# A new plan of slots in a pipelined convolution, attention and experts kernel

## What was changed

A slot is one of the 64 groups of a step. The eight parts of the convolution's first half move from slots 3 to 10 to slots 4 to 11, and the tail's second output transpose from slot 11 to slot 3; the pairs in TOGETHER follow. One expert moves from slot 46 to 47, and the experts' biases from slots 47 and 49 to 46 and 49. On VectorE the values of the second heads are placed in slot 8 instead of 12, those of the first in slot 38 instead of 57, the second half of the group means is done in slot 62 instead of 56, and some cosine parts, token moments and normalisations move by one or two slots. GpSimd mixes two more blocks before it makes the group's reciprocal deviation. No instruction is added or removed, and no size changes.

```diff
--- before.py
+++ after.py
@@ -74,8 +74,8 @@
 
     jobs = [(0, "tail", "expert", 7, 1)]
     jobs += [(1 + n, "finish", "combine", 1, n) for n in range(2)]
-    jobs += [(3 + n, "conv", "conv", 0, n) for n in range(8)]
-    jobs += [(11, "tail", "image", 1, 0)]
+    jobs += [(4 + n, "conv", "conv", 0, n) for n in range(8)]
+    jobs += [(3, "tail", "image", 1, 0)]
     jobs += [(12, "finish", "features", 0, 0)]
     jobs += [(13 + 8 * i + j, "finish", "hidden", i, j) for i in range(2) for j in range(CHUNKS)]
     jobs += [(17 + 8 * i + n, "finish", "project", i, n) for i in range(2) for n in range(4)]
@@ -85,9 +85,9 @@
     jobs += [(39 + i, "conv", "tokens", i, 0) for i in range(2)]
     jobs += [(41 + i, "keys", "key", i, 0) for i in range(2)]
     jobs += [(45, "finish", "turn_gates", 0, 0)]
-    jobs += [(47 + 2 * i, "finish", "expert_bias", i, 0) for i in range(2)]
+    jobs += [(46 + 3 * i, "finish", "expert_bias", i, 0) for i in range(2)]
     jobs += [(at, "finish", "expert", n // 2, n % 2)
-             for n, at in enumerate((43, 44, 46, 48, 52, 53, 54, 55, 56, 57, 58, 59, 61, 62, 63))]
+             for n, at in enumerate((43, 44, 47, 48, 52, 53, 54, 55, 56, 57, 58, 59, 61, 62, 63))]
     jobs += [(50 + n, "attend", "combine", 0, n) for n in range(2)]
     jobs += [(60, "finish", "image", 0, 0)]
     return sorted(jobs, key=lambda job: job[0])
@@ -95,7 +95,7 @@
 
 JOBS = schedule()
 
-TOGETHER = (1, 3, 5, 7, 9, 17, 19, 25, 27, 29, 32, 34, 50)
+TOGETHER = (1, 4, 6, 8, 10, 17, 19, 25, 27, 29, 32, 34, 50)
 
 IN_PARTS = ("conv", "combine", "project")
 CONV_PARTS = ((0, 4, 7, 11, 14, 18, 21, 24, 27), (0, 4, 8, 12, 16, 20, 24, 27))
@@ -745,14 +745,16 @@
                     mix(base, where, 3)
                 if "attend" in stages:
                     layer_rstd(1, step, 0)
+                if "finish" in stages:
+                    mix(base, where, 4)
+                    mix(base, where, 5)
                 if "pre" in stages:
                     pool.wait_ge(group_stats_ready, pre + 1)
                     link(nc.gpsimd.tensor_tensor(group_rstd[:, 0:1], group_stats[:, 1, 0:1], eps[:, 0:1], ALU.add))
                     nc.gpsimd.tensor_tensor(group_rstd[:, 1:2], group_rstd[:, 0:1], minus_half[:, 0:1],
                                             ALU.pow).then_inc(group_rstd_ready, 1)
                 if "finish" in stages:
-                    for blk in range(4, 7):
-                        mix(base, where, blk)
+                    mix(base, where, 6)
                 pool.sem_clear(pool_step)
 
             step_program(START[0][0], START[0][0] % UNROLL, START[0][1])
@@ -1099,7 +1101,7 @@
 
                 for group in range(GROUPS):
                     if "attend" in stages:
-                        if group == 12:
+                        if group == 8:
                             place_values(1, step, 0)
                         if group == 48:
                             divide_sums(step, 0)
@@ -1155,7 +1157,7 @@
                         if group == 37:
                             made("turn_tokens", 0, 0)
                             split_normed3(0)
-                        if group == 51:
+                        if group == 52:
                             made("turn_tokens", 1, 0)
                             split_normed3(1)
                         if 39 <= group < 42:
@@ -1170,7 +1172,7 @@
                     if "keys" in stages:
                         if group == 4:
                             normalise(0, keyed, 1, tokens[keyed_kept], normed[keyed_kept]).then_inc(normed_ready, 1)
-                        for part, at in enumerate((12, 12, 13, 14, 16, 17, 17, 18, 19, 20, 23, 24)):
+                        for part, at in enumerate((13, 14, 15, 16, 17, 17, 18, 19, 20, 20, 23, 24)):
                             if group == at:
                                 cosine_part(part, keyed)
                         for at, first, end in ((26, 1, 3), (27, 3, 5), (30, 5, 6), (32, 6, 7), (33, 7, 8)):
@@ -1180,22 +1182,24 @@
                             split_products(0)
                         if group == 35:
                             split_products(1)
-                        if group == 57:
+                        if group == 38:
                             place_values(0, step, 2)
                     if "pre" in stages:
                         if group in (44, 45):
                             channel_moments(pre, group - 44)
-                        if group in (55, 56):
-                            group_moments(group - 55)
+                        if group == 55:
+                            group_moments(0)
+                        if group == 62:
+                            group_moments(1)
                     if "conv" in stages:
-                        for part, at in enumerate((46, 47, 50, 52)):
+                        for part, at in enumerate((46, 47, 50, 51)):
                             if group == at:
                                 if part == 0:
                                     made("tokens", 1, 0)
                                 token_moments(0, tokens[kept], range(2 * part, 2 * part + 2), part % 2 == 1)
                         if group == 61:
                             normalise(0, conv, 0, tokens[kept], normed[kept], range(0, 2))
-                        if group == 62:
+                        if group == 63:
                             normalise(0, conv, 0, tokens[kept], normed[kept], range(2, 4)).then_inc(normed_ready, 1)
 
                         if 1 <= group < 4 and not (isinstance(step, int) and conv == 0):
```

## The computation

```python
x = x + conv3x3(group_norm(x, G=32)) + bias            # 32 images, 128 channels
t = to_tokens(x)                                       # 1024 tokens of 128
u = layer_norm(t)
q = products of cosines(heads(u) + rx_theta)           # 16 heads of 8; q = k = v
x1 = layer_norm(u + softmax(q q^T / sqrt(8)) q @ w_comb.T + b_comb)
f = cos(x1[..., :8]) * cos(ry_theta)
x2 = layer_norm(x1 + relu(f @ w1.T + b1) @ w2.T + b2)
t = t + x2
p = softmax(layer_norm(t) @ router_w + router_b)       # 8 experts, best 2, renormalised
t = t + sum over the two of p_k * (layer_norm(t) @ expert_w[k] + expert_b[k])
return from_tokens(t)
```

## The kernel as it stood

| | us |
|---|---|
| time, median of 3 runs | 4434.96 |
| lowest and highest | 4434.45, 4435.84 |
| the profiled execution's own time | 4435.8 |
| its span | 4433.9 |
| TensorE busy | 4134.8 (93%) |
| ScalarE busy | 3897.0 (88%) |
| VectorE busy | 3356.4 (76%) |
| GpSimd busy | 1769.2 (40%) |

### Its profile

The page is one execution under the profiler, slowest core; times in us unless marked ns, Lnnn a source line. Parts: engine busy times, 40 slices in busy tenths (PEclk is TensorE's granted clock), DMA queues, the critical chain, the costliest instruction groups (busy, mean ns, idle before and its releaser), DMA issues.

```text
span 4433.9 us, 81516 instructions
## 1 busy us (share of the span) xinstructions
PE 4134.8 (93%) x32580; PEld 1307.9 (29%) x32580; DVE 3356.4 (76%) x7789; ACT 3897.0 (88%) x4129; POOL 1769.2 (40%) x2058
## 2 busy tenths in 40 slices
PE   3899999999999999999999999999999999999995
PEld 1233323333323333223333223333223333223222
DVE  7477777777877777877777777777777777777755
ACT  0999999998999998999998999998999999999991
POOL 1124444334444334444334444334444334444324
PEclk7999999999999999999999999999999999999997
DMA  2110111110111110111110111110111111111100
GB/s 71 37 37 27 44 48 35 48 38 31 44 48 36 48 37 32 44 47 36 48 36 33 44 46 37 48 35 34 44 45 38 49 32 36 44 45 33 44 15 10
DMA packets 82235, 175.36 MB, mean 40 GB/s; under 512 B 6288, under 2 KB 7640, under 8 KB 81856
## 3 DMA queue, kind: packets, MB, share of 16 engines
q1 hardware_dynamic: 79568, 169.24, 11.8%
q10 hardware_dynamic: 2288, 0.92, 0.1%
HBM read 86.18 MB, written 83.89 MB: 38 GB/s over the span
## 4 chain that ended last, share of the span: by engine, by line
PE 70%; DVE 18%; ACT 8%; issue 1%; POOL 1%; DMA 0%; SPq 0%; DVEq 0%; POOLq 0%
PE sums_acc L475 32%; PE scores L455 11%; PE bank L502 9%; ACT probs L635 8%; PE bank L566 7%; PE bank L550 6%; PE bank L516 2%; DVE hidden L1083 2%; DVE values L943 1%; DVE block_stats L853 1%; DVE context L1018 1%; DVE padded L847 1%; DVE x L1080 1%; DVE attended L1064 1%; DVE deviation L818 1%
## 5 line engine op out<-in xcount | busy, mean ns | idle before, releaser
L635 ACT ACTIVATE probs<-scores 128x1024 f32<-128x1024 f32 x4096 | 3895.4, 1033 | 425.4 <-PE scores L455 368.1
L475 PE MATMUL sums_acc<-probs,values 128*32 128x512 f32 x16384 | 2115.3, 607 | 10.4 <-DVE sums L1009 10.1
L455 PE MATMUL scores<-queries,keys 32*128 32x512 f16 x8192 | 814.2, 388 | 51.1 <-ACT probs L635 40.7
L687 POOL TENSOR_TENSOR hidden<-hidden 128x512 f32<-128x512 f32 x256 | 340.5, 1330 | 1014.1 <-DVE x L1080 779.1
L660 POOL TENSOR_TENSOR variance<-token_stats,eps 128x4 f32<-128x4 f32 x256 | 89.7, 350 | 1178.9 <-DVE token_stats L856 1178.9
L475 PEld LDWEIGHTS sums_acc<-probs,values 128*32 128x32 f32 x16384 | 366.1, 108 | 640.0 <-issue 558.7
L1083 DVE TENSOR_TENSOR hidden<-bank,gates_unscaled 128x512 f32<-128x512 f32 x500 | 343.3, 687 | 254.6 <-PE bank L566 229.5
L455 PEld LDWEIGHTS scores<-queries,keys 32*128 32x128 f16 x8192 | 206.2, 91 | 920.8 <-ACT probs L635 562.4
L502 PE MATMUL bank<-padded,w_conv 128*128 128x512 f16 x1674 | 415.3, 388 | 53.0 <-DVE padded L847 53.0
L566 PE MATMUL bank<-w_expert,normed 128*128 128x512 f16 x1500 | 411.0, 383 | 25.9 <-DVE hidden L1083 24.1
L662 POOL TENSOR_TENSOR rstd<-variance,minus_half 128x4 f32<-128x4 f32 x256 | 262.8, 1026 | 20.1
(11 more groups left out here) (209 smaller groups left out, 4117.0 us busy)
## 6 DMA issues: line engine op xcount, KB each, us to landing
key_rows<-turned SPq DMA_DIRECT2D x128, 256.0 KB
query_rows<-turned SPq DMA_DIRECT2D x128, 256.0 KB
keys<-key_rows SPq DMA_DIRECT2D x128, 256.0 KB
queries<-query_rows SPq DMA_DIRECT2D x128, 256.0 KB
image<-in_x SPq DMA_DIRECT2D x32, 512.0 KB, 3.3
out_image<-image_out SPq DMA_DIRECT2D x32, 512.0 KB, 3.0
sums<-in_conv_w SPq DMA_DIRECT2D x1, 576.0 KB, 5.4
probs<-in_expert_w SPq DMA_DIRECT2D x1, 512.0 KB, 7.8
```

Source lines behind the costliest of these rows:

```text
L455: last = nc.tensor.matmul(scores[pair % 3][:, head % 2 * HALF:(head % 2 + 1) * HALF], keys[rows, quad, 128 * blk:128 * (blk + 1)], queries ...
L475: last = nc.tensor.matmul(sums_acc[STRIP * head:STRIP * (head + 1), :], values[:, blk, 8 * (quad // 2) + 2 * head + quad % 2, :], probs[:, ...
L635: nc.scalar.activation(probs[:, at % RING, :], scores[at % 3][:, :], ACT.Exp, scale=SCORE_SCALE).then_inc(probs_ready, 1)
L687: link(nc.gpsimd.tensor_tensor(pair[:, 0, :], pair[:, 0, :], pair[:, 1, :], ALU.add))
```

## Timing with the edit

The kernel now needs 2.5% less time.

The kernel takes 4323.37 us (median; 4323.07 to 4323.46) against 4435.4 us before: ratio 0.9747, 95% interval 0.9731 to 0.9764, so 112 us faster.

The account below looks back on a forecast made before the run. The prediction took TensorE as the limit, busy 129.01 of 133.5 us per steady image. Savings of 1.0 + 1.8 + 0.7 less costs of 1.2 + 0.4 gave 1.9 us, over some 31 images 59 us: 4435 to 4376 us, range 4340 to 4420.

Parts of the forecast that it names:

- 1.9 us an image: Whole steady image: 1.0 + 1.8 + 0.7 - 1.2 - 0.4 us, the predicted saving in a 133.5 us step.
- the wait for the features: TensorE's wait for the copied features: all 1.8 us should go once values and two cosine parts leave slot 12.
- 1.6 us of new costs: Booked against the saving: 1.2 us at the last expert, 0.4 us for VectorE's later work around slots 0 to 4.
- 0.2 us kept of the convolution's wait: Padded image's 1.2 us wait ahead of the convolution: 0.2 us stays because the tail's image takes the bank before it.
- the three waits: TensorE waits for padded image (1.2 us), copied features (1.8), expert's bank (0.7): 3.7 of 4.5 us idle.
- the placing of the values: VectorE, slot 12: 2.25 us ahead of the features' copy; it moves to slot 8, said to have room.
- the cost booked at slot 62: Group means' second half returns there as 2.8 us of work, partly absorbed by VectorE's idle time; 1.2 us wait booked.
- 1.2 us of a new wait at the last expert: New TensorE wait booked because the group means' second half, 2.8 us of VectorE work, moves to slot 62.
- 0.4 us after it: Cost booked for VectorE's later work around slots 0 to 4.
- 31 images: Some 31 images that overlap like the steady one, at 1.9 us each: 59 us less.

## Afterwards

### Why the prediction was right in its direction and wrong in its size

**The main cause.** The gain of 112 us comes from TensorE no longer standing still three times in each image's step, above all from the two cosine parts of VectorE that left slot 12, where they held up the copy of the features out of the only bank. Moved alone, the cosine parts brought 58 us (4378.7 against 4436.6 us). The later convolution, with the values and the group means, brought 50 us on top of them (4329.1 us), and all of the rest of the plan about 6. Of the 28 steady steps of before, 10 ran at the full clock and took 132.37 us; a step of after takes 129.23. Waits of 1.8 us for features, 1.2 for the padded image, 0.7 for an expert's bank and 0.4 for copies of the hidden layer went, and 1.0 us of waiting for saved sums was added. That makes 3.1 us in each of 28 steps, 88 us. Another 18 x 1.2 = 22 us is the clock, below.

**Where it failed.** The prediction made it 1.9 us an image; the runs give 3.9. Two steps of its sum failed most: it priced the wait for the features by its length alone and had no term for the clock that fell behind it (0.8 us a step), and it booked 1.6 us of new costs where 1.0 came. Smaller misses are the waits for the hidden layer's copies, which it left out (0.4), and 0.2 us kept of the convolution's wait.

**Right: the three waits are the prize, taken together.** The prediction read waits of 1.2, 1.8 and 0.7 us in a step of 133.5 us with TensorE busy 129 us. All three are gone. The convolution's wait even went as a whole, where 0.2 us of it had been kept: the tail's transpose, now before it, held up nothing.

**Half right: what held up the features' copy.** The prediction put the placing of the values, 2.25 us, and two cosine parts ahead of this copy, had both leave slot 12, and the wait of 1.8 us went as it said. But it took the 2.25 us for the values' own. With the values moved alone the kernel took 4433.0 us against 4436.0: nothing. With them put back in the changed kernel it took 4322.6 against 4323.4: nothing again. The same two copies take 0.50 us where GpSimd is idle. In slot 12 of the kernel before GpSimd adds biases until 2118.7 us:

```profile
2116.14 1.28 POOL L704 TENSOR_TENSOR normed_of<-normed_of,bias_combine 128x512 f32<-128x512 f32 x1
2117.37 1.33 POOL L706 TENSOR_TENSOR tokens_of<-tokens_of,offset 128x512 f32<-128x512 f32 x1
```

Whatever VectorE does there of this kind is stretched: the values, or, once they had left, the cosine parts, from 0.7 to 1.7 us each. With GpSimd's additions cut to a quarter beside the values' move (three quarters of these biases are then missing from the result), the parts took their 0.7 us again and the kernel went from 4433.0 to 4349.4 us. So the first work to leave slot 12 only handed the stretch on, and the room came once the cosine parts had gone. In the Trainium skill, "GPSIMD Engine Reference", section "Key points", GpSimd shares its SBUF interfaces with VectorE, with contention for VectorE instructions in a two-port mode or with two SBUF inputs. The traces agree for two inputs: an addition of 128x32 took 1.27 us beside GpSimd and 0.19 without. Copies and scalar operations of fp32 in SBUF, with one input, were stretched too (0.50 against 2.25 us for a pair of copies, 0.7 against 1.7 us for a cosine part); in which mode they ran no row shows. The copy of the features, which reads the bank, took 0.69 us even beside an addition of GpSimd.

**Wrong in size: the cost booked at slot 62.** The prediction took the group means' half at the 2.8 us it had in slot 56, and booked 1.2 us of a new wait at the last expert and 0.4 us after it. At slot 62 it takes 1.3 us, since there GpSimd is waiting and not working, and no expert waits. What appeared instead is the wait for saved sums, from 0.2 or 0.4 to 1.2 us in a step: 0.6 at slot 63, where a normalisation now stands before the saving, and 0.6 at slot 15, where a cosine part does. With the group means moved alone this wait grew by 0.6 us a step (10.1 to 27.9 us in all), that for the expert's bank fell by 0.7 (24.1 to 3.4), and the time stayed where it was (4436.7 against 4436.0 us).

**Missing: the clock.** In 18 of 28 steady steps of before, the granted clock fell from full to 0.50, which is 1.2 against 2.4 GHz, 0 to 1.4 us after the 1.8 us of idle time had ended, and stayed there for about 3.4 us. TensorE's busy time in such a step was 129.07 us instead of 127.67, and the step 133.55 instead of 132.37. The mean clock of the span, 0.98 before and 0.986 after, hardly shows it. The number of slow steps followed that wait: all 28 with 2.5 us of it, 18 and 23 with 1.8, 18 with 1.6, 9 with 1.5, none with 0.3 or none. Each count is of one execution, and in the ten of the values' move the mean clock ran from 0.979 to 0.981, an estimated five slow steps apart (0.002 x 4430 us, with 3.4 / 2 = 1.7 us lost in each). The waits of 1.2 and 0.7 us elsewhere in the step stood in kernels without any slow steady step. Why the same wait of 1.8 us brought the slow clock in some steps and not in others stays open. "TensorE: Matmul & The Clock Gate" in the Trainium skill, section "What's actually happening", has the same two levels, 1.2 GHz after idle time and 2.4 GHz when busy; the traces show both.

**The sum corrected.** The prediction had 1.9 us a step, for 31 images. With the whole convolution wait (+0.2), without the 1.6 us of booked costs but with 1.0 us at the saved sums (+0.6), with 0.4 us at hidden copies, and with the clock's 22 us spread over 28 steps (+0.8), it is 3.9 us, and 28 x 3.9 = 109 us, with 3 us more in the step after them (129.0 to 126.0): 112 us, as measured. Not separated by a run is how the 50 us split between the convolution and the group means once the cosine parts are out. The waits between those two kernels fell by 35 us at the padding, 19 at the experts and 10 at the features, and rose by 11 at the sums, which speaks for the convolution but does not show it.

**Why single moves of the others showed nothing.** The convolution moved alone removed its 35 us of waits, and took 4434.6 us. TensorE then came sooner to slot 12, and stood there 2.5 us instead of 1.8 for the same features' copy, with the slow clock in every step: VectorE came sooner too, more of its work fell beside GpSimd's additions, and the values and the two cosine parts took 4.3 us instead of 3.6. The 0.7 us more in 28 steps and the ten more slow steps at 1.2 us make 32 of the 35 us. Time won ahead of a wait can be lost in it when what ends it hangs on another engine's schedule. The convolution, the values and the group means gave 50 us together where they gave none one by one.

### What to carry to other kernels

A VectorE duration read from the trace beside a busy GpSimd is no property of the instruction: look up the same instruction where GpSimd is idle, and ask what will stand in the stretched place once it is gone. When several waits lie in one loop, a single fix can show nothing while a later wait hangs on another engine, and the fixes are judged together. Compare the steps of a loop one by one, as two lengths 1.2 us apart in the same kernel showed what the clock costs behind a wait.

### What the runs showed of the hardware

An idle time of TensorE of 1.5 to 2.5 us was followed by a granted clock of 0.50 in 9 to 28 of 28 steps; the longer it was, the more often.

Beside GpSimd, a VectorE instruction was not slowed in proportion to its work, but ended shortly (0.04 to 0.55 us) behind the instruction of GpSimd beside it. The smallest case is from the group means in slot 56 of the kernel before:

```profile
2074.23 1.28 POOL L687 TENSOR_TENSOR hidden<-hidden 128x512 f32<-128x512 f32 x1 [1.07 <-DVE hidden L1083]
2074.28 1.27 DVE L818 TENSOR_TENSOR deviation<-deviation,turned_stats 128x32 f32<-128x32 f32 x1
```

It ended at 2075.55, 0.04 us after GpSimd's, and took 0.19 us where GpSimd was idle. In slot 12 the values' second copy ended 0.16 us after GpSimd's last addition. It went the other way too: with the values in slot 8, GpSimd's last addition took 1.73 us beside the cosine parts, against 1.28 in a free stretch, so both engines paid. The features' copy out of PSUM kept its 0.69 us beside this addition of GpSimd in the kernel after (it ran from 2063.59 to 2064.28):

```profile
2063.40 1.28 POOL L704 TENSOR_TENSOR normed_of<-normed_of,bias_combine 128x512 f32<-128x512 f32 x1
```
